# Selective scan in an eight-core fusion block: B and C rows interleaved in DRAM scratch, eight row slots, weights loaded later

## The diff under test

In the DRAM scratch the B row and the C row of a state now lie next to each other, so that one state is one contiguous run of 2N floats. The store of a group becomes two stores, one for B and one for C. Eight slots take the place of four; four of them lie in the memory of expert slot 0 (`ew`), which is filled only when the last rounds that use them are done. The attention weights are issued after the rows of rounds 8 to 11 (before: 3, 5, 7, 9), the MLP weights after those of rounds 12 to 14 (before: 17, 19, 20), the rows of B are stored after round 15's load (before: 12's), and the expert weights come behind the last row load (before: behind rounds 21, 23, 24 and 26), expert 1 first.

```diff
--- before.py
+++ after.py
@@ -50,7 +50,7 @@
 BLOCKS = [(l0, min(128 // GB, L - l0)) for l0 in range(0, L, 128 // GB)]
 YB = 2
 SPLIT = BLOCKS[0][1]
-NABAR, NRING, NBC, NGE = 3, 4, 4, 2
+NABAR, NRING, NBC, NGE = 3, 4, 8, 2
 BXB = 2
 SPC = 30.0
 LN_EPS, RMS_EPS = 1e-5, 1e-6
@@ -67,8 +67,8 @@
 WEIGHTS = {"win": (2, DI), "wgate": (2, DI), "wxp": (MD, 128), "wdt": (1, DI), "wout": (MD, E),
            "wgf": (2, HF), "wup": (2, HF), "wdn": (MF, E), "wqk": (2, 2 * E),
            "wv": (2, E), "wo": (MC, E), "mw1": (2, HID), "mw2": (MM, E), "gw": (2, NEXP)}
-BEHIND = {3: ("attn", ["place", "split"]), 5: ("attn", ["wqk"]), 7: ("attn", ["wv", "pick", "mb2"]), 9: ("attn", ["wo"]),
-          S + 1: ("mlp", ["mw1"]), S + 3: ("mlp", ["mw2"]), S + 4: ("mlp", ["gw", "eb2", "earlier"])}
+BEHIND = {8: ("attn", ["place", "split"]), 9: ("attn", ["wqk"]), 10: ("attn", ["wv", "pick", "mb2"]), 11: ("attn", ["wo"]),
+          12: ("mlp", ["mw1"]), 13: ("mlp", ["mw2"]), 14: ("mlp", ["gw", "eb2", "earlier"])}
 LOADS = {"first": ["vec", "ident"], "z": ["win", "wgate"], "xp": ["wxp", "wdt"],
          "ffn": ["wout", "wgf", "wup", "wdn"],
          "attn": ["place", "split", "wqk", "wv", "wo", "pick", "mb2"],
@@ -217,7 +217,7 @@
 
 def early_fusion_program(nc, dram, out):
 
-    state_rows = nc.dram_tensor("state_rows", (G, 2, S, N), F32, kind="Internal").ap()
+    state_rows = nc.dram_tensor("state_rows", (G, S, 2, N), F32, kind="Internal").ap()
     with ExitStack() as ctx:
         def sb(name, *shape, dtype=F32):
             return ctx.enter_context(nc.sbuf_tensor(name, list(shape), dtype))
@@ -261,7 +261,7 @@
 
         abar = sb("abar", 128, NABAR, NPAD)
         ring = sb("ring", 128, NRING, NPAD)
-        bc = sb("bc", 128, NBC, 2 * N)
+        bc_own = sb("bc", 128, NBC // 2, 2 * N)
         scans_end = nc.sbuf_base
 
         gf = sb("gf", 128, MF, N)
@@ -311,6 +311,11 @@
                                for name, o, shape in (("first_lo", 0, (2, HID)), ("second_lo", 2 * HID, (MM, E))))
         ge_lo = at(aligned(ge_at), "ge_lo", 128, NGE, MM, N)
 
+
+        bc_ew = at(ew_at, "bc_early", 128, NBC // 2, 2 * N, dtype=F32)
+        assert NBC // 2 * 2 * N <= EW
+        bc = [bc_ew[:, k, :] for k in range(NBC // 2)] + [bc_own[:, k, :] for k in range(NBC // 2)]
+
         early = pT[:, :, :].rearrange("p a l -> p (a l)")
         cw = cut(early, 0, KC, E)
         halves = [slice(0, KC // 2), slice(KC // 2, KC)]
@@ -338,7 +343,7 @@
         s_set = {n: signal(f"scaled_{n}", 0) for n in ("front", "attn")}
         s_conv, e_conv = signal("conv_done", 1), signal("conv_evac", 1)
         s_h0 = [signal(f"tokens_in_{g}", 0) for g in range(G)]
-        s_rows = signal("state_rows_out", 16)
+        s_rows = signal("state_rows_out", 32)
         s_bc = [signal(f"bc_in_{r}", 0) for r in range(NBC)]
         s_out = signal("out_written", 16 * NT * GB)
         s_norm, s_tr, e_tr = norms("normalised", NT), norms("transposed", 1), norms("transposed_evac", 2)
@@ -413,7 +418,7 @@
             return P[:, BXB:BXB + 2, :].rearrange("p k n -> p (k n)")[:, 0:NPAD]
 
         def b_or_c(j, part):
-            row = bc[:, j % NBC, part * N:part * N + N]
+            row = bc[j % NBC][:, part * N:part * N + N]
             return tok(row).unsqueeze(1).to_broadcast([128, MD, GB, L])
 
         def own(view, t):
@@ -472,7 +477,9 @@
             load(LOADS["ffn"], s_load["ffn"])
             def rows_out(g):
                 sp.wait_ge(e_xpj.sem, e_xpj.at(g))
-                sp.dma_start(state_rows[g].rearrange("a s n -> (a s) n"), xd[g][R:R + 2 * S, :]).then_inc(s_rows.sem, 16)
+                for part in range(2):
+                    r = R + S * part
+                    sp.dma_start(state_rows[g, :, part, :], xd[g][r:r + S, :]).then_inc(s_rows.sem, 16)
 
             rows_out(0)
             for g in range(G):
@@ -480,18 +487,20 @@
                 for j in range(S * g, S * g + S):
                     if j >= NBC:
                         sp.wait_ge(s_hc.sem, j - NBC + 1)
-                    sp.dma_start(bc[:, j % NBC, :].rearrange("p (a n) -> p a n", a=2),
-                                 state_rows[g, :, j % S, :].partition_broadcast(128)).then_inc(s_bc[j % NBC].sem, 16)
+                    sp.dma_start(bc[j % NBC], state_rows[g, j % S].rearrange("a n -> (a n)").partition_broadcast(128)
+                                 ).then_inc(s_bc[j % NBC].sem, 16)
 
                     if j in BEHIND:
                         stage, names = BEHIND[j]
                         load(names, s_load[stage])
-                    elif j == S - NBC:
+                    elif j == S - 1:
                         rows_out(1)
-                    elif j in (S + 5, S + 8):
-                        first_layer((j - S - 5) // 3, (j - S - 5) // 3)
-                    elif j in (S + 7, S + 10):
-                        second_layer((j - S - 7) // 3, (j - S - 7) // 3)
+
+            first_layer(1, 1)
+            second_layer(1, 1)
+            sp.wait_ge(s_hc.sem, G * S - NBC // 2)
+            first_layer(0, 0)
+            second_layer(0, 0)
             for g in range(G):
 
                 for slot in range(2):
@@ -1165,7 +1174,8 @@
                     dve.wait_ge(s_dtp.sem, s_dtp.at(g))
                     T.tensor_scalar(dt[g][:, m, :], P[:, PLACES["dt", g, m][0], 0:N], V("bdt", m), None, ALU.add
                                     ).then_inc(s_dtb[g].sem, 1)
-                    dve.wait_ge(s_dtb[g].sem, 1)
+                    before = ORDER[DVE_][:ORDER[DVE_].index(item)]
+                    dve.wait_ge(s_dtb[g].sem, 1 + sum(u[:2] == ("dt", g) for u in before))
                     T.scalar_tensor_tensor(out=cl[:, m, :], in0=dt[g][:, m, :], scalar=-1.0, in1=dt[g][:, m, :],
                                            op0=ALU.mult, op1=ALU.min).then_inc(s_neg.sem, 1)
                 elif kind == "dtend":
```

## The computation

```python
def selective_scan(z, W_xproj, W_dt, b_dt, A_log, D_skip):
    xdbl = jnp.einsum('bld,kd->blk', z, W_xproj)
    dt_in, Bm, Cm = jnp.split(xdbl, [DT_RANK, DT_RANK + D_STATE], axis=-1)
    dt = jax.nn.softplus(jnp.einsum('blr,dr->bld', dt_in, W_dt) + b_dt)
    A = -jnp.exp(A_log)
    A_bar = jnp.exp(dt[..., None] * A)
    Bx = (dt * z)[..., None] * Bm[:, :, None, :]
    def comb(e1, e2):
        a1, b1 = e1
        a2, b2 = e2
        return (a1 * a2, a2 * b1 + b2)
    _, h = jax.lax.associative_scan(comb, (A_bar, Bx), axis=1)
    return jnp.einsum('blds,bls->bld', h, Cm) + D_skip * z
```

## Where the time went without the edit

| what | value |
|---|---|
| time, median of 3 runs | 351.88 us (351.56 to 353.44) |
| span of the profiled execution (core 4, the slowest) | 352.2 us (cores: 344.5 to 352.2) |
| TensorE busy | 296.9 us (84%) |
| VectorE busy | 225.6 us (64%) |
| ScalarE busy | 180.5 us (51%) |
| GpSimd busy | 83.3 us (24%) |
| rounds: first and last L1189 | 34.5 and 155.6 us |
| VectorE idle before L1189, released by the row loads | 6.8 us in 8 waits; the first, before round 0 of A, 0.55 us |
| row loads (L483) | 32 of 282 KB written, median 6.2 us from issue to landing |
| one issue of a row load on SyncE | median 0.36 us |

### Its profile

One profiled execution on the slowest core, in us unless ns is written; L12 is line 12 of the kernel. 1 busy time (PEld: TensorE's weight loads), 2 busy tenths in 40 slices (PEclk: granted clock), 3 DMA queues, 4 the chain that ended last, 5 costly groups with the idle time before them and its releaser, 6 DMA issues.

```text
span 352.2 us, 4893 instructions; the slowest of 8 cores (344.5 to 352.2 us)
## 1 busy us (share of the span) xinstructions
PE 296.9 (84%) x1770; PEld 216.0 (61%) x1770; DVE 225.6 (64%) x394; ACT 180.5 (51%) x359; POOL 83.3 (24%) x71
## 2 busy tenths in 40 slices
PE   2694397573888996998869999699999999999997
PEld 2562263231355754544636777487877888879996
DVE  2545989799899768999666235585176005557572
ACT  1128456792635853832532253745782523776770
POOL 0170446463546626542020110200000102000000
PEclk9999589969698998999999999969999999999999
DMA  7924589866588984300000000002051000021331
GB/s 168 308 75 61 131 129 108 115 103 78 141 151 162 152 199 78 82 3 2 0 2 0 0 3 0 2 0 91 0 159 47 23 2 0 3 89 30 128 93 25
DMA packets 15651, 25.93 MB, mean 74 GB/s; under 512 B 1864, under 2 KB 12276, under 8 KB 15628
## 3 DMA queue, kind: packets, MB, share of 16 engines
q1 hardware_dynamic: 15416, 25.51, 34.3%
q10 hardware_dynamic: 212, 0.12, 0.2%
HBM read 25.12 MB, written 0.51 MB: 73 GB/s over the span
## 4 chain that ended last, share of the span: by engine, by line
PE 58%; DVE 18%; DMA 12%; issue 4%; ACT 3%; POOL 2%; SPq 1%; DVEq 0%; ACTq 0%; POOLq 0%
PE P L543 15%; DMA bc<-state_rows 10%; DVE ring L1198 8%; PE P L613 5%; DVE P L1189 5%; PE P L551 4%; PE P L552 4%; PE P L759 3%; DMA pT<-in_patches 2%; PE P L782 2%; PE P L783 2%; PE P L784 2%; POOL ring L1335 2%; PE P L760 2%; PE P L762 2%
## 5 line engine op out<-in xcount | busy, mean ns | idle before, releaser
L613 PE MATMUL P<-ring,ident 128*128 128x462 f32 (+1 forms) x128 | 61.9, 619 | 21.4 <-POOL ring L1335 21.3
L1335 POOL TENSOR_TENSOR ring<-ring,bc 128x846 f32<-128x846 f32 x32 | 58.6, 1831 | 68.1 <-DVE P L1189 65.9
L1198 DVE TENSOR_TENSOR_SCAN ring<-abar,P 128x852 f32<-128x852 f32 x32 | 61.7, 1927 | 2.0 <-issue 1.2
L613 PEld LDWEIGHTS P<-ring,ident 128*128 128x128 f32 x128 | 25.6, 216 | 46.2 <-POOL ring L1335 31.4
L792 ACT ACTIVATE abar<-dt,negA 128x282 f32<-128x282 f32 x96 | 43.1, 519 | 11.8 <-DVE ring L1198 11.7
L792 ACT ACTIVATE ge<-P,vec 128x282 f32<-128x282 f32 x48 | 23.5, 498 | 36.6 <-PE P L763 36.2
L1189 DVE TENSOR_TENSOR P<-zu,bc 128x846 f32<-128x846 f32 x32 | 33.5, 1047 | 9.1 <-DMA bc<-state_rows 6.8
L792 ACT ACT_TABLE_LOAD x19 | 24.4, 1283 | 8.1 <-DVE cxT L1267 4.6
L1310 POOL TENSOR_TENSOR sm<-sm,half 128x6 f32<-128x6 f32 (+1 forms) x8 | 9.5, 1188 | 71.4 <-DVE sm L997 32.0
L543 PE MATMUL P<-ew,ge 128*128 128x192 f32 (+1 forms) x144 | 25.5, 327 | 0.0
L543 PEld LDWEIGHTS P<-ew,ge 128*128 128x128 f32 (+1 forms) x144 | 20.4, 161 | 3.7 <-issue 1.2
(11 more groups left out here) (196 smaller groups left out, 629.6 us busy)
## 6 DMA issues: line engine op xcount, KB each, us to landing
bc<-state_rows SPq DMA_DIRECT2D x32, 282.0 KB, 6.2
ew<-in_ew SPq DMA_DIRECT2D x6, 768.0 KB, 5.8
ew<-in_ew SPq DMA_DIRECT2D x6, 576.0 KB, 5.3
w_mw<-in_mw SPq DMA_DIRECT2D x1, 768.0 KB
pT<-in_cw SPq DMA_DIRECT2D x2, 288.0 KB, 4.1
w_mw<-in_mw SPq DMA_DIRECT2D x1, 576.0 KB
w_wgf<-in_wgf SPq DMA_DIRECT2D x1, 512.0 KB, 7.0
w_wup<-in_wup SPq DMA_DIRECT2D x1, 512.0 KB, 7.9
```

Source lines behind the costliest of these rows:

```text
L613: last = mm(P[:, bank + i, 0:MD * GB * (cols.stop - cols.start)], ident[:, :], h[:, :, cols], start=(k == 0), stop=(k == S - 1))
L1198: T.tensor_tensor_scan(ring[:, j % NRING, :], abar[:, j % NABAR, :], bx_in_psum(), 0.0, ALU.mult, ALU.add).then_inc(s_h.sem, 1)
L1335: Q.tensor_tensor(v, v, b_or_c(j, 1), ALU.mult).then_inc(s_hc.sem, 1)
```

## Forecast, written ahead of the run

The scan's rounds, paced by VectorE, were taken to bound 33 to 120 us, with only its waits for row loads to win. -2.25 - 3.0 + 0.4 = -4.85 us gave 347.0 us, range 343.5 to 351.0 us.

## On the chip

Run time went down by 0.69%.

| what | before | changed |
|---|---|---|
| first comparison, 20 executions each, median | 352.98 us | 350.5 us |
| ratio of changed to before | | 0.9931 (0.9904 to 0.9957) |
| second comparison (told below), median | 354.55 us | 349.01 us |
| ratio of changed to before | | 0.9848 (0.9805 to 0.989) |
| profiled execution, slowest core | 352.2 us (core 4) | 350.5 us (core 7) |

The change is faster in both comparisons, by under 1% and by 1.5%. In the first it gains about half of the forecast 4.85 us (352.98 - 350.5 = 2.5 us), in the second a little more than the forecast (354.55 - 349.01 = 5.5 us). Some executions of either kernel ran with one die at a lower clock; the ratios leave them out.

The account below looks back on a forecast made before the run.

Parts of the forecast that it names:

- the four slots and the small packets: Scan rounds: four slots give a row load about 9 us; eight slots and half the packets leave only the first wait.
- 2.25 us for group A's waits: Group A's rounds: of 6.8 us of VectorE waits for row loads, 2.25 us lie on the path in full.
- 3.0 of 4.0 us for group B's: Later stretch of the scan: 4.0 us of VectorE waits for row loads go, of which 3.0 us count as won.
- the discount: Group B's rounds: 3.0 of 4.0 us counted, as TensorE uses most of an earlier arrival, then its matmul queue takes over.
- core 4's sum of 4.85 us: Whole kernel: -2.25 us and -3.0 us of waits won, 0.4 us added by the second store, together -4.85 us.
- 0.4 us for the second store: Before round 0: splitting the 1.74 us store adds one more issue, about 0.4 us.
- The fear of a slower time by late expert weights or a slow first load: Load burst delays first or group B rows, expert 0 comes late: 2 us more than won, about 354 us; slower 0.05.

Follow-up runs that it names:

- second comparison: The changed kernel itself, measured again on one chip beside the kernel before with late expert weights: 349.01 us, ratio 0.9848 (0.9805 to 0.989) to the kernel before.

## Looking back

### Why the prediction was right in its mechanism and went wrong on its size

The main cause of the outcome: in the kernel before, VectorE, which sets the pace of the scan's rounds, waited for the loads of the B and C rows, and the change takes these waits away. On core 4, the slowest before, they were 6.8 us in eight waits and became 0.7 us in one; from the first to the last multiplication by a B row (32 rounds, 16 for each of the two groups of samples, A and B) it took 121.1 us and now takes 114.0 us; its span fell from 352.2 to 345.4 us. With 24 of the 32 row loads left out altogether the rounds took 112.6 to 114.3 us on the eight cores, so the changed kernel (113.3 to 114.2 us) has no such time left. The metric gained less than core 4, 2.5 us in one comparison and 5.5 us in the other, because the slowest core is another one once the waits are gone.

**The step that the four slots and the small packets make the waits: right as far as it went, but a third cause was missing, and the three overlap.** With the new layout alone, the median landing of a row load on core 4 fell from 6.2 to 4.0 us, the waits were gone but for one of 0.2 us ahead of the first round, and the kernel took 0.9894 (0.9856 to 0.9931) of the time before. With eight slots and later weights alone, the loads landed as late as before (medians of 4.5 to 6.2 us over the cores), no core waited over 0.3 us, and it took 0.9897 (0.9855 to 0.9938). The late waits, 4.0 us on core 4, came from expert weights between the row loads: with these alone moved behind the last row load they were gone on all cores, and the kernel took 0.9875 (0.9834 to 0.9916). The prediction had put them down to slots and packets. The parts do not add up, because each removes the same waits. Eight slots with the weights where they were was not run, so what the slots do by themselves is open. Moving the MLP weights ahead is a cost by itself: the changed kernel with only four slots waited again, 1.2 and 0.4 us on core 4, right behind them, and 0.4 to 2.1 us on seven of the eight cores.

**The step that counted 2.25 us for group A's waits and 3.0 of 4.0 us for group B's: near for the core it was taken from, but the reason given for the discount doesn't hold.** On core 4 the first 16 rounds became 57.3 - 54.2 = 3.1 us shorter and the next 15 intervals 63.7 - 59.8 = 3.9 us. These are its windows from 36 to 52 us and around 135 us (seventh number: granted clock), before and then changed, where everything from the rounds on comes about 6 us earlier:

```profile
36.00:52.00 16.00, 11.28 (x29) 7.14 (x30) 14.19 (x12) 6.89 (x19) 7.30 (x4) 0.68 0.67 132
...
133.00:143.00 10.00, 7.64 (x30) 4.86 (x30) 8.79 (x9) 4.78 (x12) 5.65 (x4) 0.83 0.44 69
```

```profile
36.00:52.00 16.00, 11.29 (x32) 6.71 (x32) 15.38 (x13) 8.15 (x22) 7.57 (x5) 0.79 0.66 202
...
127.00:137.00 10.00, 8.17 (x40) 4.95 (x38) 9.86 (x11) 5.42 (x15) 5.74 (x4) 1.00 0.45 152
```

In group A the intervals with the waits shrank by 1.9 us. The other 1.3 us are one interval, 4.6 us before and 3.3 us after, ahead of these waits. It follows the clock and not the loads. Over the 64 cores of the eight profiles it took 4.2 to 4.8 us where TensorE had stood at 1.2 GHz for about 10 us in the first rounds (as on core 4 before), and 3.3 to 3.8 us where it had done so for about 7 us (as on core 4 changed). Both occur in either kernel, so on core 4 this was luck.

In group B the three waits of 4.0 us in total had made their intervals only 2.75 us longer. A discount was due, but not because TensorE's own queue of matmuls took over: in the changed kernel VectorE waits there for ScalarE instead, 0.8 us. The other 1.2 us are an interval with no row load in it. Before, TensorE stood idle for 3.9 us until the normalised tokens came, then ran in part at 1.2 GHz (0.83 in the window), so that the query and key product came late and VectorE waited for it. In the changed kernel TensorE's wait was 1.2 us, the clock stayed at 2.4 GHz (1.00), and VectorE didn't wait. The two lines of VectorE, before and then changed, and the 0.8 us of the changed kernel (start us, us, what, idle before):

```profile
140.82 0.45 DVE L1234 TENSOR_TENSOR qk_lo<-P,qk_hi 128x282 fp32r<-128x282 f32 x1 [1.07 <-ACT qk_hi L792]
```

```profile
116.86 0.45 DVE L1237 TENSOR_TENSOR gf<-gf,P 128x282 f32<-128x282 f32 x1 [0.81 <-ACT gf L801]
...
133.74 0.45 DVE L1244 TENSOR_TENSOR qk_lo<-P,qk_hi 128x282 fp32r<-128x282 f32 x1
```

The same stands on cores 5 and 7 of the kernel before (TensorE idle for 3.3 and 3.2 us, VectorE then for 1.2 and 1.1 us), and on none of the 61 other cores of the eight profiles, where TensorE's wait there was 1.1 to 2.4 us. No run kept the clock apart from the waits, so this rests on these rows. The Trainium skill, "TensorE: Matmul & The Clock Gate", What's actually happening, says that a busy array releases the throttle and that idleness brings it back; these rows agree.

**The step that made core 4's sum of 4.85 us the change of the metric: wrong, and this is the failure.** The metric is the slowest of eight cores, and the waits differed from core to core: 6.8, 4.4, 3.1, 2.3, 1.9 and 1.9 us on six cores and none on two, whose rounds took 112.7 and 114.0 us already. Averaged over the eight cores the rounds became 116.6 - 113.8 = 2.8 us shorter, and not 7.1 us as on core 4. Once the waits are gone, the slowest core is another one, held by something else. In the profiled pair core 4 gained 6.8 us, the slowest of cores 0 to 5 of the changed kernel took 346.6 us, 5.6 us less than core 4 before, and yet the metric's own core gained only 352.2 - 350.5 = 1.7 us, since cores 6 and 7 took its place. They lost their time in the expert stage, where the change only moves the loads of the weights, for which no core waited: from the first expert matmul to the end they took 128.2 and 127.9 us, the other six 121.8 to 122.2 us. These are windows of core 5 of the changed kernel, and then the same of core 7, on the same die:

```profile
280.00:297.00 17.00, 16.68 (x113) 14.30 (x112) 7.94 (x35) 7.72 (x15) 2.55 (x4) 1.00 0.00 0
...
315.00:330.00 15.00, 15.00 (x134) 14.78 (x132) 9.99 (x18) 11.16 (x24) 0.00 (x0) 1.00 0.45 147
```

```profile
280.00:297.00 17.00, 16.69 (x113) 14.31 (x112) 7.95 (x35) 7.12 (x14) 2.55 (x4) 1.00 0.00 0
...
315.00:330.00 15.00, 15.00 (x120) 14.94 (x120) 7.88 (x14) 9.14 (x16) 0.00 (x0) 0.81 0.29 93
```

Both are busy all the time from 315 to 330 us; at a granted clock of 0.81 core 7 does 120 matmuls where core 5 does 134. Such a fall explains the profiled pair, not the whole result. The slowest core's span was 352.8 us before and 346.9 us changed in the median of one comparison (11 and 5 executions), and 351.0 and 347.9 us where the two kernels are taken from different comparisons (15 executions each); the median over all cores went from 349.6 to 345.1 us and from 349.1 to 345.9 us. With the 2.5 us of the first comparison, whose spans before are not on record, the gain of the metric is anywhere from 2.5 to 5.9 us. That 4.85 us lies among these is luck: the sum of one core's waits less a discount says nothing of the core that is slowest once they are gone.

**The step that added 0.4 us for the second store: too much.** On core 4 the first round began at 34.52 us before and with the change, and VectorE waited 0.69 us ahead of it in place of 0.55 us; on the slowest core of the changed kernel the two stores took 0.33 + 1.56 = 1.9 us in the chain, against 1.74 us.

**The fear of a slower time by late expert weights or a slow first load: it didn't come true.** The first row load took 5.7 us in the chain, against 6.0 us, and the stretch behind the first expert matmul was about 122 us wherever the clock held, as in the kernel before (121.4 to 122.9 us).

What stays open is the exact size. The changed kernel took 0.9931 (0.9904 to 0.9957) of the time before in one comparison and 0.9848 (0.9805 to 0.989) in another, and these intervals do not meet; the kernel before alone had medians of 352.98 and 354.55 us in them, the changed one 350.5 and 349.01 us. Whether the waits of the kernel before vary that much between comparisons was not seen, as its profile is of one execution only. One part of the profiled pair is chance in any case: the first round began at 35.6 us before and 34.3 us changed on the average core, and at 34.5 us in the kernel before with only the expert weights moved, which changes nothing up to there. Both comparisons say faster; the forecast ratio, 347.0 / 351.88 = 0.986, is outside the first interval and inside the second. The predicted time of 347.0 us is below both measured ones.

### What to carry to other kernels

When a metric is the slowest of several cores, sum up a wait for every core before counting it: here the slowest core's rounds became 7.1 us shorter and the average core's 2.8 us, as two cores had no waits at all. Look also at what a wait does behind itself: here waits of VectorE left TensorE idle, its clock fell, and three cores waited another 1.1 to 1.2 us. Loads that come late can be made faster, asked for earlier, or kept clear of other loads ahead of them in the queue; where each of these alone is enough, one of them is worth the whole gain and the others add nothing. Weights moved ahead between small urgent loads delayed these by 0.4 to 2.1 us a core with four slots, and not at all with eight.

### What the runs showed of the hardware

With the same 25.51 MB on the queue and rows of 2,256 bytes in place of 1,128 for each partition, 11,352 packets in place of 15,416, the share of the DMA engines' time was 23.1 to 26.6% over the cores in place of 28.2 to 34.3%, with nothing else changed but the split store. The bytes alone do not set the cost of a load here; their packets do as well. The Trainium skill, "DMA: Bandwidth & Descriptors", Specifications, puts the least transfer for line rate at 512 B, so by it both sizes would run alike; here the longer one landed in 3.8 to 4.5 us and the shorter one in 4.3 to 6.2 us (medians of the eight cores), and the measurement decides.

A short fall of TensorE's clock has a price that repeats from core to core. Over the 58 cores of the eight profiles that had no late wait for a row load, the last 15 intervals of the rounds took 58.1 to 58.2 us where the clock stayed at 2.4 GHz from 100 us to the last round, and 59.7 to 59.9 us where it fell to 1.2 GHz once in between. In the changed kernel these were four cores each, with a granted clock of 1.00 and of 0.93 to 0.94 from 105 to 130 us. Both sorts of core stand in each of the eight profiles.

The granted clock of TensorE can stand at 0.81 on two cores of a die (6 and 7) while core 5 of the same die stays at 1.00 in the same program. The Trainium skill, "TensorE: Matmul & The Clock Gate", Part 1: The HAM clock gate, Seeing it yourself, tells of a current limiter that takes a whole die to 13/16 of the clock, 0.81, under dense matmuls of three or more cores; the level agrees with these rows, the whole die does not, as cores 4 and 5 kept the full clock to the end.
